# Spreading the preparation of w2 over four batches in the first pass of a quantised feed-forward part

## What was changed

The 16 parts of w2 are spread over batches 0 to 3, one behind each row tile, where batches 0 and 1 had two per row tile. The two remaining maxima of w2 are taken in batches 0 and 1, each after output tile 10, where both were in batch 0 (after tiles 5 and 11). The rings for rounded and widened rows (xq8, xqb) have four places instead of two. The first four row tiles are turned in four PSUM banks instead of two, and placed by ScalarE (0 and 2) and VectorE (1 and 3). The scale and rounded bias of the first product (s1, round_bias), and the widened scale of w2, are computed on VectorE after batch 4, where the first two stood ahead of batch 0 and the last after it. Some places in SBUF for kept tiles are moved to make room.

```diff
-        xq8 = sb("xq8", [P, 2, D], U8)
-        xqb = sb("xqb", [P, 2, D], BF16)
+        xq8 = sb("xq8", [P, TT, D], U8)
+        xqb = sb("xqb", [P, TT, D], BF16)
...
+        def x_bank(number):
+            return (turning_bank + banks_45)[number] if number < TT else turning_bank[number % 2]
...
-        W2_PART = KT * FT // 4 // 2
+        W2_PARTS = KT * FT // 4
...
+            def turn_tile(src, place, bank, number, widened, turned):
                 pe.wait_ge(widened, number + 1)
-                if not (isinstance(number, int) and number < 2):
-                    pe.wait_ge(placed, number - 1)
                 for k in range(4):
...
+            def turn_x(number):
+                if number >= TT:
+                    pe.wait_ge(x_placed, number - 1)
+                turn_tile(xqb, number % TT, x_bank(number), number, x_bf16, x_turned)
+            def turn_w2(number):
+                if number >= 2:
+                    pe.wait_ge(w2_placed, number - 1)
+                turn_tile(wb, number % 2, banks_45[number % 2], number, w2_bf16, w2_turned)
...
             def first_product(n):
...
                     if f % 4 == 2 and n < B - 1:
-                        t = f // 4
-                        turn_tile(xqb, turning_bank, n * TT + (TT + t), x_bf16, x_turned, x_placed, t % 2)
-                    if f % 2 == 1 and n < 2:
-                        turn_tile(wb, banks_45, n * W2_PART + f // 2, w2_bf16, w2_turned, w2_placed)
+                        turn_x(n * TT + (TT + f // 4))
+                    if f % 4 == 3 and n < KT:
+                        turn_w2(n * FT // 4 + f // 4)
...
             for t in range(TT):
-                to_bf16(xqb, xq8, t, t % 2, x_int8, x_bf16, x_turned)
-                if t > 0:
+                to_bf16(xqb, xq8, t, TT, x_int8, x_bf16, x_turned)
+                if t % 2 == 1:
                     x_place(0, t - 1)
-            x_place(0, TT - 1)
...
-            def first_pass(n, last, w2_part):
+            def first_pass(n):
                 for t in range(TT):
-                    if w2_part is not None:
-                        for i in range(w2_part * W2_PART + 2 * t, w2_part * W2_PART + 2 * t + 2):
-                            w2_round(i)
-                            if i > 0:
-                                w2_place(i - 1)
-                    if not last:
-                        to_bf16(xqb, xq8, n * TT + (TT + t), t % 2, x_int8, x_bf16, x_turned)
+                    if n < B - 1:
+                        to_bf16(xqb, xq8, n * TT + (TT + t), TT, x_int8, x_bf16, x_turned)
+                    if n < KT:
+                        w2_round(n * FT // 4 + t)
+                    if n < B - 1:
                         x_place(n + 1, t)
+                    if n < KT:
+                        w2_place(n * FT // 4 + t)
...
             def x_round(i, t):
...
-                if not (isinstance(i, int) and i == 0 and t < 2):
-                    dve.wait_ge(x_bf16, i * TT + (t - 1))
+                if i > 0:
+                    dve.wait_ge(x_bf16, i * TT + (t + 1 - TT))
...
+            for t in range(1, TT, 2):
+                dve.wait_ge(x_turned, t + 1)
+                dve.tensor_copy(xqT[:, :, t * P:(t + 1) * P],
+                                x_bank(t).bitcast(BF16)[:, 0:4 * P].rearrange("p (k n) -> p k n", k=4)).then_inc(x_placed, 1)
...
-                    if n == 0 and f in (5, 11):
-                        w2_step(2 if f == 5 else 3)
+                    if n in (0, 1) and f == 10:
+                        w2_step(n + 2)
...
-            link(dve.tensor_scalar(s1[:, :], s_w1[:, :], s_in, None, ALU.mult))
-            dve.wait_ge(small2_in, 32)
...
-            round_bias(b1q[:, :], b1_c[:, :], s1[:, :], rnd_a[:, 0:FT], rnd_b[:, 0:FT], rnd_c[:, 0:FT])
-            first_product(0)
-            dve.tensor_copy(s_w2_wide[:, :, :], s_w2[:, :].unsqueeze(2).to_broadcast([P, KT, P])
-                            ).then_inc(wide_ready, 1)
-            for n in range(1, B):
+            for n in range(B):
                 first_product(n)
+                if n == KT:
+                    dve.tensor_copy(s_w2_wide[:, :, :], s_w2[:, :].unsqueeze(2).to_broadcast([P, KT, P])
+                                    ).then_inc(wide_ready, 1)
+                    link(dve.tensor_scalar(s1[:, :], s_w1[:, :], s_in, None, ALU.mult))
+                    dve.wait_ge(small2_in, 32)
+                    round_bias(b1q[:, :], b1_c[:, :], s1[:, :], rnd_a[:, 0:FT], rnd_b[:, 0:FT], rnd_c[:, 0:FT])
```

More of the change, by code:

```diff
@@ L272, in build @@
         kept_at = back_at + GROUP[2] * S * 4
-        assert kept_at + 4 * S * 4 <= x_nat_at
+        assert kept_at + 2 * S * 4 <= x_nat_at
         xqT_at = WT_at["o"]
@@ L280, in build @@
         kept_places = ([WT_at["k"] + i * S * 4 for i in range(16)] + [xqT_at + KT * 2 * S * 2 + i * S * 4 for i in range(4)]
-                       + [kept_at + i * S * 4 for i in range(4)] + [x_nat_at + i * D * 4 for i in range(2)]
-                       + [c_nat_at + (2 + i) * D * 4 for i in range(2)] + [res_at + i * D * 4 for i in range(2)]
+                       + [kept_at + i * S * 4 for i in range(2)] + [x_nat_at + i * D * 4 for i in range(2)]
+                       + [c_nat_at + (2 + i) * D * 4 for i in range(2)] + [res_at + i * D * 4 for i in range(4)]
                        + [x_nat_at + (2 + i) * D * 4 for i in range(2)] + [xT_at + i * S * 4 for i in range(16)])
@@ L285, in build @@
         W2_FREE = kept_places.index(x_nat_at + 2 * D * 4) // STAYS
-        assert len(kept) == B * STAYS and W2_FREE >= 2
+        assert len(kept) == B * STAYS and W2_FREE >= KT
         back = [[sb(f"back{q}", [P, GROUP[q], S], F32, where)
@@ L782, in values @@
                 mm.then_inc(values_ready, 1)
-            def turn_tile(src, bank_pair, number, widened, turned, placed, parity=None):
-                parity = number % 2 if parity is None else parity
-                bank = bank_pair[parity].bitcast(BF16)
+            def turn_tile(src, place, bank, number, widened, turned):
                 pe.wait_ge(widened, number + 1)
-                if not (isinstance(number, int) and number < 2):
-                    pe.wait_ge(placed, number - 1)
                 for k in range(4):
-                    tr = pe.transpose(bank[:, cut(k)], src[:, parity, cut(k)], ident_b[:, :])
+                    tr = pe.transpose(bank.bitcast(BF16)[:, cut(k)], src[:, place, cut(k)], ident_b[:, :])
                 tr.then_inc(turned, 1)
+            def turn_x(number):
[6 more added lines that the diff above has]
+                turn_tile(wb, number % 2, banks_45[number % 2], number, w2_bf16, w2_turned)
             def seen_before(uses):
@@ L840, in batch @@
                                 emptied(("Q", KT - 1), b, first, last)
-                            turn_tile(wb, turning_bank, n, w1_bf16, w1_turned, w1_placed)
+                            if n >= 2:
+                                pe.wait_ge(w1_placed, n - 1)
+                            turn_tile(wb, n % 2, turning_bank[n % 2], n, w1_bf16, w1_turned)
             batch(0, 0, True, False)
@@ L857, in _ @@
             for t in range(TT):
-                turn_tile(xqb, turning_bank, t, x_bf16, x_turned, x_placed)
+                turn_x(t)
             def first_product(n):
@@ L870, in first_product @@
                     if f % 4 == 2 and n < B - 1:
-                        t = f // 4
-                        turn_tile(xqb, turning_bank, n * TT + (TT + t), x_bf16, x_turned, x_placed, t % 2)
-                    if f % 2 == 1 and n < 2:
-                        turn_tile(wb, banks_45, n * W2_PART + f // 2, w2_bf16, w2_turned, w2_placed)
+                        turn_x(n * TT + (TT + f // 4))
+                    if f % 4 == 3 and n < KT:
+                        turn_w2(n * FT // 4 + f // 4)
             for n in range(B):
                 first_product(n)
-            pe.wait_ge(w2_placed, 2 * W2_PART)
+            pe.wait_ge(w2_placed, W2_PARTS)
             pe.wait_ge(wide_ready, 1)
@@ L953, in attn_high, with to_bf16 @@
                 hi_part(aT[0][:, c, j * P:(j + 1) * P], value_bank).then_inc(attn_hi, 1)
-            def to_bf16(dst, src, number, parity, rounded, widened, turned):
+            def to_bf16(dst, src, number, ring, rounded, widened, turned):
                 act.wait_ge(rounded, number + 1)
-                if not (isinstance(number, int) and number < 2):
-                    act.wait_ge(turned, number - 1)
-                act.copy(dst[:, parity, :], src[:, parity, :]).then_inc(widened, 1)
+                if number >= ring:
+                    act.wait_ge(turned, number + 1 - ring)
+                act.copy(dst[:, number % ring, :], src[:, number % ring, :]).then_inc(widened, 1)
             def w1_place(n):
@@ L971, in x_place @@
                 act.copy(xqT[:, :, i % 2 * S + t * P:i % 2 * S + (t + 1) * P],
-                         turning_bank[t % 2].bitcast(BF16)[:, 0:4 * P].rearrange("p (k n) -> p k n", k=4)
```

(28 more changed lines are left out.)

## The program it belongs to

```python
def quant_act_uint8(x):
    s = jnp.maximum(jnp.max(x), EPS) / 255.0
    return jnp.clip(jnp.round(x / s), 0.0, 255.0) * s, s
def quant_weight_int8_perchannel(w):
    s = jnp.maximum(jnp.max(jnp.abs(w), axis=1, keepdims=True), EPS) / 127.0
    return jnp.clip(jnp.round(w / s), -128.0, 127.0) * s, s[:, 0]
def quant_linear(x, w, b):                      # bias rounded to steps of s_in * s_w
    xq, s_in = quant_act_uint8(x); wq, s_w = quant_weight_int8_perchannel(w)
    return jnp.einsum('btd,fd->btf', xq, wq) + jnp.round(b / (s_in * s_w)) * (s_in * s_w)
h = jax.nn.relu(quant_linear(layernorm(x), w1, b1))   # w1: 2048 x 512
x = x + quant_linear(h, w2, b2)                       # w2: 512 x 2048
```

## The kernel as it stood

| | |
|---|---|
| time, median of 3 runs (lowest to highest) | 996.45 us (995.19 to 998.35) |
| profiled execution, its own time / its span | 995.8 us / 994.1 us |
| TensorE matmuls busy (PE) | 886.4 us, 89% of the span |
| VectorE (DVE) / ScalarE (ACT) / GpSimd (POOL) busy | 76% / 56% / 52% |
| 720 to 730 us: PE / DVE / ACT busy | 8.44 / 8.46 / 8.60 of 10 us, granted clock 1.00 |
| 760 to 800 us: PE / DVE / ACT busy | 40.00 / 35.08 / 13.08 of 40 us, granted clock 1.00 |

### Profiler output for the unedited kernel

The page is one execution under the profiler, slowest core; times in us unless marked ns, Lnnn a source line. Parts: engine busy times, 40 slices in busy tenths (PEclk is TensorE's granted clock), DMA queues, the critical chain, the costliest instruction groups (busy, mean ns, idle before and its releaser), DMA issues.

```text
span 994.1 us, 19368 instructions
## 1 busy us (share of the span) xinstructions
PE 886.4 (89%) x6724; PEld 587.0 (59%) x6724; DVE 753.1 (76%) x2174; ACT 556.7 (56%) x1697; POOL 519.1 (52%) x563
## 2 busy tenths in 40 slices
PE   4789999999999999999999999567589998799885
PEld 3666777777777777777777777335244443234332
DVE  3466768778778777777877876877677887999885
ACT  2355656556565565665665665553584331678662
POOL 4135865865865865865875875334000000276667
PEclk8998999999999999999999999756799999999998
DMA  9200021120120120120120120711546766558854
GB/s 309 93 1 1 15 82 44 37 93 33 44 96 23 54 96 23 54 86 33 54 86 33 58 83 27 271 44 34 157 172 220 245 233 224 178 191 265 274 202 158
DMA packets 48464, 110.05 MB, mean 111 GB/s; under 512 B 7536, under 2 KB 7536, under 8 KB 47856
## 3 DMA queue, kind: packets, MB, share of 16 engines
q1 hardware_dynamic: 48368, 108.82, 32.2%
HBM read 73.67 MB, written 35.13 MB: 109 GB/s over the span
## 4 chain that ended last, share of the span: by engine, by line
PE 54%; DVE 14%; issue 12%; ACT 8%; POOL 7%; DMA 3%; SPq 0%; POOLq 0%; ACTq 0%; DVEq 0%
PE banks L670 25%; PE banks L867 9%; PE banks L761 6%; PE banks L750 6%; PE banks L780 5%; POOL y_out L646 3%; POOL x_res L640 3%; PE banks L707 3%; DMA x_res<-x_rows 2%; ACT probs L938 2%; DVE pT L1203 2%; DVE neg_max L1194 2%; DVE banks L1181 2%; PE banks L792 1%; DVE res_stats L1168 1%
## 5 line engine op out<-in xcount | busy, mean ns | idle before, releaser
L590 POOL TENSOR_TENSOR pT<-pT,sides_T 128x512 f32<-128x512 f32 x128 | 165.6, 1294 | 157.1 <-ACT pT L948 155.5
L938 ACT ACTIVATE probs<-banks,neg_max 128x128 f32<-128x128 f32 x512 | 181.9, 372 | 33.4 <-DVE neg_max L1194 31.3
L599 POOL TENSOR_TENSOR probs<-probs,recip 128x512 f32<-128x512 f32 x128 | 133.0, 1048 | 74.8 <-DVE recip L1199 74.2
L1181 DVE COPY_PREDICATED banks<-below,banks 128x256 f32<-128x256 int32 x256 | 96.6, 424 | 81.0 <-issue 80.6
L948 ACT COPY pT<-banks 128x512 f32<-128x512 f32 x128 | 75.3, 588 | 126.7 <-PE banks L761 126.7
L895 PE MATMUL banks<-w2T,hq 128*128 128x512 bf16 x512 | 120.6, 391 | 21.4 <-DVE hq L1417 21.4
L867 PE MATMUL banks<-xqT,w1T 128*128 128x512 bf16 x512 | 120.0, 384 | 0.7 <-ACT xqT L971 0.7
L780 PE MATMUL banks<-pT,v 128*32 128x128 f32 x2048 | 87.0, 288 | 23.8 <-DVE pT L1203 23.8
L938 ACT ACTIVATION_READ_ACCUMULATOR probs<-banks,neg_max 128x1 f32 x512 | 107.5, 210 | 0.0
L895 PEld LDWEIGHTS banks<-w2T,hq 128*128 128x128 bf16 x512 | 48.3, 100 | 93.5 <-DVE hq L1417 33.2
L1417 DVE CAST hq<-h 128x512 bf16<-128x512 uint8 x128 | 96.9, 811 | 3.0 <-ACT h L1077 3.0
(11 more groups left out here) (157 smaller groups left out, 1969.2 us busy)
## 6 DMA issues: line engine op xcount, KB each, us to landing
h_groups<-ring SPq DMA_DIRECT2D x14, 768.0 KB, 3.8
c_nat<-in_ctx SPq DMA_DIRECT2D x8, 1024.0 KB, 7.4
x_rows<-res SPq DMA_DIRECT2D x32, 256.0 KB, 2.0
x_in<-x_rows SPq DMA_DIRECT2D x32, 256.0 KB, 3.5
x_res<-x_rows SPq DMA_DIRECT2D x32, 256.0 KB, 4.0
h_groups<-ring SPq DMA_DIRECT2D x14, 512.0 KB, 2.9
x_nat<-in_x SPq DMA_DIRECT2D x8, 768.0 KB, 5.0
res<-in_x SPq DMA_DIRECT2D x24, 256.0 KB, 3.2
```

The lines of the kernel that those rows point to most:

```text
L590: pool.tensor_tensor(pT[:, 2, :].rearrange("p (h q) -> p h q", h=HG), pT[:, 0, :].rearrange("p (h q) -> p h q", h=HG), sides_T[:, 1, :].un ...
L599: pool.tensor_tensor(probs[:, r, :, :], probs[:, r, :, :], recip[:, r, :].unsqueeze(2).to_broadcast([P, HG, P]), ALU.mult).then_inc(probs_ ...
L938: last = act.activation(probs[:, r, h, :], score_bank[h][:, n * 2 * P:n * 2 * P + P], ACT.Exp, scale=-1.0, bias=neg_max[:, r, h:h + 1], ac ...
L1181: last = dve.copy_predicated(four[:, :, 0, :], below[:, :].bitcast(I32).unsqueeze(1).to_broadcast([P, 2, P]), four[:, :, 1, :])
```

## Forecast, written ahead of the run

ScalarE bounds batches 0 and 1 of the first pass, TensorE the rest and, after the change, all batches. 43.1 - 33.0 - 1.8 - 3.6 - 1.8 + 0.4 = 3.3 us gained gives 993.1 us, range 989.5 to 997.0.

## On the chip

New time over old: 0.9977, so close to no change.

The changed kernel takes 994.47 us (median of 20 runs, 992.06 to 997.66), the kernel before, run beside it, 997.13 us (993.75 to 998.35). The ratio is 0.9977, with a 95% interval of 0.9967 to 0.9986: 2.3 us gained, between 1.4 and 3.3.

What follows compares the result with a forecast made beforehand.

Steps and rivals of the forecast that it cites:

- the likeliest case: Whole kernel: chance 0.52 that the change makes it faster, against 0.33 for within 0.3% and 0.15 for slower.
- this mechanism: First pass, batches 0 and 1: ScalarE sets the pace at 5.11 us per row tile; spreading w2 makes TensorE the limit.
- TensorE as the new limit: Batches 0 to 3: TensorE needs 3.89 us per row tile, ScalarE about 3.4; batches 0 and 1 take 31.1 us.
- The way to slower that was named: Sixteen row tiles: waits between four engines cost another 0.5 us each, 8 us in all, ending at 1001 us; slower 0.15.
- The price in batches 2 and 3: Batches 2 and 3 get 16 x 0.22 = 1.8 us longer in all, for their parts of w2 on TensorE.
- The maxima of w2 right before a rounding of x: Each remaining maximum holds VectorE about 2.6 us before the next x rounding; TensorE loses about 1.8 us twice.
- The 0.8 us that the chain was said to have to spare: Chain of the next x rows, behind each maximum of w2: some 0.8 us of slack before TensorE stalls.
- The bias steps moved from a hidden place to the border after batch 4: Border after batch 4: about 2.4 us of VectorE work moves there and costs another 1.8 us.
- The start: Start of the first pass: placing by two engines begins it about 0.4 us earlier.
- the half clock at the start: Batch 0: the first eight matmuls run at half clock (3.60 us), adding 1.9 us to batches 0 and 1.
- 43.1 - 33.0 - 3.6 + 0.4: First pass: batches 0 and 1 before, 31.1 plus 1.9 us after, two stalls of 1.8 us, and the earlier start.
- The second pass: Behind the first pass: it should shift along unchanged.

## Review

### Why the prediction was right, and where a size was off

The prediction was 993.1 us, 3.3 us gained, in a range of 989.5 to 997.0; measured were 994.47 us and 2.3 us gained (1.4 to 3.3). The direction and the range held; the likeliest case, faster by over 0.3%, was a little too hopeful, since the gain is 0.23%. In the traces the length of the first pass, between the two reductions over the partitions on GpSimd (the maximum of x and the maximum of h), fell from 138.75 to 136.09 us.

- **The main cause.** The kernel gained because of the new schedule of w2, its 16 parts spread from two batches over four. With two parts of w2 per row tile, ScalarE set the pace (36.14 us busy in the 43.12 of batches 0 and 1, with TensorE waiting for its widened x tiles); with one part TensorE sets it. With the old w2 schedule alone put back, the pass went from 136.09 to 140.58 us and the kernel from a ratio of 0.9977 to 1.0035 against the kernel before. The prediction named this mechanism. It did not name that ScalarE's order changed too, the x tile now ahead of the part of w2. From the 0.49 us that ScalarE waited per row tile before, that is worth 3.9 us at most (an estimate), where batches 0 and 1 fell from 43.12 to 37.25 us, and to 33.87 with the two maxima cut in pieces as well; how much of the gain is the order was not measured.
- **TensorE as the new limit, with matmuls and transposes of 3.89 us per row tile.** It held: 15.60 us for batch 3, four row tiles of 3.90. The way to slower that was named, another 0.5 us of waits per row tile, did not come about. The price in batches 2 and 3, forecast as 1.8 us, measured 31.37 - 29.40 = 1.97 us.
- **The maxima of w2 right before a rounding of x, forecast as 1.8 us lost twice.** Held. Batch 1 took 17.41 us where batch 3 took 15.60, so 1.8 us. With each maximum taken in four quarters, a little further from the next rounding, both stalls went: batch 0 fell from 19.84 to 18.27 us, batch 1 to 15.60, and the pass was 3.53 us shorter, the kernel 0.9947 of the one before. The 0.8 us that the chain was said to have to spare stood in no row; the stall of 1.8 for 2.6 us of VectorE work bears it out here.
- **The bias steps moved from a hidden place to the border after batch 4, forecast as 1.8 us lost.** Held. TensorE waited 1.75 us there; with the steps back ahead of batch 0 the wait was gone and the pass 2.11 us shorter, the kernel 0.995 of the one before. So this part of the change was a loss.
- **The start, forecast 0.4 us earlier by placing the first rows with two engines.** With the rings, banks and placing of the rows as before the pass was 0.43 us longer, but the agreement is in part luck: the first product begins 0.66 us earlier than in the kernel before (4.76 in place of 5.42 us after the first rounding), and some 0.3 us of it are lost again at half clock. Batches 1 to 3 kept their lengths, so the rings of four show no gain.
- **The step that was off: the half clock at the start, sized as 1.9 us from the first eight matmuls.** In the changed kernel nearly all of the first twelve ran at half clock, 1.2 GHz (eleven recorded ones took 4.80 us, granted clock 0.52), where twelve take 2.59 us later; before them TensorE had done only sixteen short transposes, with pauses. In the kernel with the quartered maxima, which has the same start and all twelve on record, they took 5.26 us, a loss of 2.7 us. (The kernel before showed a part of this: the four matmuls behind its first eight took 1.23 us, where four take 0.86 later.) From the first rounding of x to the start of batch 2 the kernel before took 752.64 - 704.10 = 48.54 us and the changed one 748.74 - 706.73 = 42.01: 6.5 us gained where 43.1 - 33.0 - 3.6 + 0.4 = 6.9 was forecast. (The terms are batches 0 and 1 before and after, the two maxima and the start.) From there to the end of the pass 3.9 us were given back where 1.8 for the w2 parts in batches 2 and 3 and 1.8 for the bias steps, 3.6 in all, were forecast. Hence 2.66 us in the traces for the 3.3 forecast.

The three single steps add up: 4.49 us for the new schedule of w2 with its own stalls, 0.43 for the rows, less 2.11 for the bias steps, is 2.81; the traces show 2.66. The second pass, which was to shift along unchanged, is not part of this: from the second reduction to the end the span holds 152.33 us before and 151.06 after, and between 151.06 and 153.44 in the six kernels, though none of them was meant to change it.

On the reduction, the Trainium skill ("VectorE: DVE Perf Modes", section "Rules for kernel authors") says to expect a tensor_reduce at the plain rate and to consider restructuring where it is on the hot path. The traces agree: 2.28 us for 2048 numbers and 0.68 for 512, so 1.6 us for 1536 numbers, about 1.04 ns each; a maximum in four pieces paid here although the pieces take longer in sum. On the two rates of matmuls, the Trainium skill ("TensorE: Matmul & The Clock Gate", section "Wait — 56ns, not 53.3ns?") gives 426.7 ns cold and 215.7 ns warm for 512 columns. Both agree: twelve took 2.59 us at granted clock 1.00, 216 ns each, and at the start of the kernel with the quartered maxima ten successive weight loads lie 3.84 us apart from first to last, 427 ns each.

Not tried were the bias steps ahead of batch 0 together with the quartered maxima, ScalarE's new order with w2 still in two batches, and an unbroken maximum further from the next rounding.

### What to carry to other kernels

When one engine's side work limits a stage, spread it until the next engine is the limit, and price what the spreading adds to the later stages. Then look at the chain that feeds that engine one tile ahead: here a stretch of VectorE work put close ahead of its producer step came out of the end time but for some 0.6 to 0.8 us (2.6 us of a maximum and its small steps cost 1.8, 2.35 us of bias steps cost 1.75), while the maximum in short pieces further from that step, and the bias steps ahead of the first tile, were free. Steps that were hidden where they stood should not be moved without asking what waits behind them in the new place.

### What was not expected of the hardware

The part ahead of the first pass, the same work in the kernel before, the changed one and its four variants, comes in two lengths. The windows from 25 to 50 us of the kernel before

```profile
25.00:50.00 25.00, 19.20 (x108) 15.01 (x107) 11.92 (x27) 8.63 (x21) 4.39 (x5) 0.93 0.27 91
```

and of the changed kernel

```profile
25.00:50.00 25.00, 18.79 (x92) 14.20 (x90) 9.83 (x21) 6.91 (x13) 4.23 (x5) 0.80 0.25 88
```

show granted clocks of 0.93 and 0.80. The four other traces fall in the same two groups: 0.93 with the rows as before and with the quartered maxima, 0.80 with the old w2 schedule and with the bias ahead. Where it was 0.93 the GpSimd reduction ahead of the pass began at 702.94 to 703.40 us, where it was 0.80 at 705.65 to 706.29. These 3 us are as large as the gain, and in the profiled pair they went against the change: the passes differ by 2.66 us, the spans by 1.3 only (994.1 and 992.8), for the first pass begins 2.63 us later and the part behind it is 1.27 us shorter. Why the clock differs, and whether the group belongs to the kernel or to the execution, stays open with one profile per kernel. Spans of single profiles can therefore not be compared for a change of this size, lengths of the stage can.

Also, VectorE copied a transposed tile from PSUM in 0.42 us where ScalarE took 0.59.
